# Reordering the projection, convolution and gate work of a gated delta layer

**Profile.** One profiled execution on the slowest core, in us unless ns is written; L12 is line 12 of the kernel. 1 busy time (PEld: TensorE's weight loads), 2 busy tenths in 40 slices (PEclk: granted clock), 3 DMA queues, 4 the chain that ended last, 5 costly groups with the idle time before them and its releaser, 6 DMA issues. The chain is left out here.

```text
span 1546.8 us, 31192 instructions
## 1 busy us (share of the span) xinstructions
PE 1343.9 (87%) x12873; PEld 755.9 (49%) x12881; DVE 919.5 (59%) x2130; ACT 675.9 (44%) x972; POOL 312.0 (20%) x394
## 2 busy tenths in 40 slices
PE   7999997995532995798999989999789999989999
PEld 3355544552422874363555545436235555555436
DVE  3899965746884236665999945333445565535431
ACT  5587785645230202644777772111434444352110
POOL 4340440000326003005100000110333434210110
PEclk9999998998555697999999998999679999998999
DMA  3222200000314000003222030000300000000000
GB/s 89 59 42 62 61 2 32 1 12 1 102 41 78 2 5 0 15 1 59 42 34 43 14 100 1 0 9 0 62 10 16 14 17 14 9 1 0 1 0 28
DMA packets 51807, 41.64 MB, mean 27 GB/s; under 512 B 26497, under 2 KB 41970, under 8 KB 51666
## 3 DMA queue, kind: packets, MB, share of 16 engines
q1 hardware_dynamic: 51666, 39.65, 11.9%
HBM read 20.33 MB, written 3.43 MB: 15 GB/s over the span
## 5 line engine op out<-in xcount | busy, mean ns | idle before, releaser
L586 DVE TENSOR_REDUCE row_max_pieces<-psum 128x1 f32<-128x512 f32 (+3 forms) x672 | 407.2, 647 | 123.0 <-PE psum L481 120.8
L685 ACT ACTIVATE probs<-psum 128x1024 f32<-128x1024 f32 (+7 forms) x384 | 343.8, 900 | 217.8 <-PE psum L481 217.4
L535 PE MATMUL psum<-probs,v_ones 128*32 128x256 f32 (+1 forms) x2688 | 239.2, 376 | 8.6 <-POOL probs L470 4.2
L481 PE MATMUL psum<-q_all,k_head 97*32 97x512 f32 (+3 forms) x1536 | 192.3, 492 | 3.5 <-issue 3.5
L481 PE MATMUL psum<-k_stack,q_stack 96*32 96x512 bf16 x2048 | 162.6, 387 | 5.4 <-DVE row_max_pieces L586 3.1
L481 PE MATMUL psum<-q_stack,k_stack 97*32 97x512 bf16 x2048 | 160.7, 384 | 0.0
L535 PEld LDWEIGHTS psum<-probs,v_ones 128*32 128x32 f32 x2688 | 88.3, 109 | 85.3 <-POOL probs L470 21.2
L481 PE MATMUL psum<-k_head_bf,q_all_bf 80*32 80x512 bf16 (+3 forms) x768 | 96.1, 346 | 4.7 <-ACT k_head L2218 3.3
L481 PEld LDWEIGHTS psum<-q_all,k_head 97*32 97x32 f32 x1536 | 78.8, 110 | 34.2 <-issue 8.4
L481 PEld LDWEIGHTS psum<-k_stack,q_stack 96*32 96x32 bf16 x2048 | 58.1, 97 | 72.1 <-DVE row_max_pieces L586 20.4
L481 PEld LDWEIGHTS psum<-q_stack,k_stack 97*32 97x32 bf16 x2048 | 59.2, 97 | 51.0 <-ACT probs L685 3.7
(11 more groups left out here) (324 smaller groups left out, 2106.6 us busy)
## 6 DMA issues: line engine op xcount, KB each, us to landing
q_stack<-arena SPq DMA_DIRECT2D x32, 96.0 KB, 2.7
k_stack<-arena SPq DMA_DIRECT2D x32, 96.0 KB, 2.7
arena<-gd_g_sums SPq DMA_DIRECT2D x6, 512.0 KB, 5.8
q_stack<-arena SPq DMA_DIRECT2D x32, 64.0 KB, 2.3
k_stack<-arena SPq DMA_DIRECT2D x32, 64.0 KB, 2.3
x_tokens<-in_x SPq DMA_DIRECT2D x4, 256.0 KB, 3.7
k_stack<-arena SPq DMA_DIRECT2D x32, 32.0 KB, 2.3
q_stack<-arena SPq DMA_DIRECT2D x32, 32.0 KB, 2.0
```

Of the source, the lines that this page charges most:

```text
L481: last = pe.matmul(o[j:j + 32], by[:, j:j + 32], rows, **flags)
L535: last = pe.matmul(psum[32 * g:32 * g + VW, PVB, a - g * D:D], V[:, c, h, :], pr[:, n % PB, a:(g + 1) * D], start=(c == 0), stop=(c == (2 ...
L586: last = dve.reduce_max(mx[:, h % 2, qt, i:i + 1], o[:, 0:plain], AX.X)
L685: act.activation(pr[:, n % PB, q_from(c):], psum[:, 2 * (n % 2):2 * (n % 2) + 2, :].rearrange("p a n -> p (a n)")[:, q_from(c):], ACT.Exp, ...
```

**Starting point.**

| what | us |
|---|---|
| time, median of 3 runs | 1552.69 (1548.49 to 1552.86) |
| the profiled execution: time | 1548.49 |
| its span | 1546.8 |
| busy in the span: TensorE matmul | 1343.9 (87%) |
| busy in the span: VectorE | 919.5 (59%) |
| busy in the span: ScalarE | 675.9 (44%) |
| mean granted TensorE clock | 0.903 of full speed |

**Reference program.**

```python
def short_conv(x, w):                 # w has 4 taps per feature
    K = w.shape[1]
    xp = jnp.pad(x, ((0, 0), (K - 1, 0), (0, 0)))
    y = sum((xp[:, i:i + x.shape[1], :] * w[:, i] for i in range(K)))
    return jax.nn.silu(y)
...
q = short_conv(hidden_states @ Wq, conv_wq).reshape(b, t, NUM_HEADS, HEAD_K)
k = short_conv(hidden_states @ Wk, conv_wk).reshape(b, t, NUM_HEADS, HEAD_K)
v = short_conv(hidden_states @ Wv, conv_wv).reshape(b, t, NUM_HEADS, HEAD_V)
beta = jax.nn.sigmoid(hidden_states @ Wb)
g = -jnp.exp(A_log) * jax.nn.softplus(hidden_states @ Wa + dt_bias)
o = gated_delta_rule(q, k, v, g, beta)
gate = (hidden_states @ Wg).reshape(b, t, NUM_HEADS, HEAD_V)
o = o * jax.lax.rsqrt(jnp.mean(o * o, -1, keepdims=True) + EPS) * norm_weight
o = o * jax.nn.silu(gate)
return o.reshape(b, t, VALUE_DIM) @ Wo
```

**Modification.** Each engine's list gets another order. On TensorE the order in a round was projection f, gates of this round, turn f-1; now it is projection f, turn f-1, gates f. On ScalarE it was silu f-1, tap f, gate silus, copies of f-1; now it is tap f, silu f-1, copies of f-1, gate silu f. VectorE copies the columns of gate block f-1 behind the convolution of block f. The gate blocks lay two in the first round, one in each of the next four and two behind the last; now there is one in each of the seven rounds and one behind them. No instruction is added or left out.

```diff
--- before.py
+++ after.py
@@ -1135,7 +1135,6 @@
                     proj, tapped, conv = sem("proj"), sem("tap"), sem("conv")
                     silu, turned, kept = sem("silu"), sem("turned"), sem("kept")
                     gate_in, gate_out, ab_out = sem("gate_in"), sem("gate_out"), sem("ab_out")
-                    GATES = ((0, 1), (2,), (3,), (4,), (5,), (), (6, 7))
                     tri_made = sem("tri")
 
                     def loads(sp):
@@ -1198,10 +1197,11 @@
                             for f in range(NF + 1):
                                 if f < NF:
                                     project(f)
-                                for t in GATES[f]:
-                                    gates(t)
                                 if f >= 1:
                                     turn(f - 1)
+                                gates(f)
+                            for t in range(NF + 1, NT):
+                                gates(t)
 
                         @block.scalar
                         def _(act):
@@ -1211,23 +1211,23 @@
 
                             act.wait_ge(loaded, 16 * 5)
                             for f in range(NF + 1):
-                                if f >= 1:
-                                    act.wait_ge(conv, (TAPS - 1) * f)
-                                    act.activation(Y[:, f - 1, :], Y[:, f - 1, :], ACT.Silu).then_inc(silu, 1)
                                 if f < NF:
                                     act.wait_ge(proj, f + 1)
                                     act.activation(Y[:, f, :], psum[:, 2 * (f % 2):2 * (f % 2) + 2, :
                                                                     ].rearrange("p a n -> p (a n)"),
                                                    ACT.Copy, scale=cw[:, f, TAPS - 1:TAPS]).then_inc(tapped, 1)
-                                for t in GATES[f]:
-                                    gate(t)
                                 if f >= 1:
+                                    act.wait_ge(conv, (TAPS - 1) * f)
+                                    act.activation(Y[:, f - 1, :], Y[:, f - 1, :], ACT.Silu).then_inc(silu, 1)
                                     for half in range(NH2):
                                         n = 2 * (f - 1) + half
                                         act.wait_ge(turned, n + 1)
                                         act.activation(YT[:, 4 * half:4 * half + 4, (f - 1) * P:f * P],
                                                        psum[:, 4 + n % 2, :].rearrange("p (t n) -> p t n", t=4),
                                                        ACT.Copy).then_inc(kept, 1)
+                                gate(f)
+                            for t in range(NF + 1, NT):
+                                gate(t)
 
                         @block.vector
                         def _(dve):
@@ -1245,9 +1245,9 @@
                                     dve.scalar_tensor_tensor(Y[:, f, i:], src[:, 0:S - i],
                                                              cw[:, f, TAPS - 1 - i:TAPS - i], Y[:, f, i:],
                                                              ALU.mult, ALU.add).then_inc(conv, 1)
-                                for t in GATES[f]:
-                                    keep_ab(t)
-                            for t in GATES[NF]:
+                                if f >= 1:
+                                    keep_ab(f - 1)
+                            for t in range(NF - 1, NT):
                                 keep_ab(t)
 
 
```

**Effect.** The edit cost 0.86% of the run time.

| | kernel before | kernel after |
|---|---|---|
| time, median of 5 runs, us | 1551.75 (1548.35 to 1552.86) | 1562.20 (1556.35 to 1567.48) |
| ratio to before, 95% interval | | 1.0086 (1.0059 to 1.0112) |
| the profiled execution: span, us | 1546.8 | 1567.1 |
| the stage, first projection to the next stage's table load, us | 44.49 (327.47 to 371.96) | 58.65 (326.54 to 385.19) |
| mean granted TensorE clock | 0.903 | 0.901 |

The account below looks back on a forecast made before the run. The prediction took a serial chain over ScalarE and TensorE to bound each round of the stage at 8.0 us. Four rounds 8.0, start -1.3 and tail 2.6 gave 9.3; 1552.7 + 9.3 = 1562.0 us, range 1556 to 1567 us.

Parts of the forecast that it names:

- The round: Projection, handoff, tap, silu, turn and gates run in series: 8.0 us against 6.05, about 8.0 us over four rounds.
- The start: Block 1 starts 1.3 us earlier, as one gate product, not two, lies ahead of its projection.
- The tail: At the stage's end two gate products and their silus follow the last turn: about 2.6 us more.
- The sum of these: Over the stage, 8.0 - 1.3 + 2.6 = 9.3 us slower.
- The clock: TensorE's granted clock should stay at its upper level in the stage; no loss counted, more if it fell.
- The strongest way to the other side: Silu runs while TensorE projects; TensorE's 5.64 us sets the round: about 1552 us; within 0.3% had chance 0.10.
- The way out of the stage: All engines meet at the stage's end, so the 9.3 us loss passes through whole.

**Why the prediction was right, and where steps of it missed.**

The kernel became slower by 13.3 us (9.2 to 17.4), and its stage by 14.2 us. The main cause: the two new orders together close a ring. ScalarE does the tap of block f before the silu of f-1, TensorE turns f-1 only after that silu, multiplies the gates after the turn, and projects f+1 last. Every part now waits for the one before it, and a round takes 8.01 us at the upper clock where it took 6.05. Over four rounds that is 7.8 of the 14.2 us; TensorE's clock, which fell in that ring, and a longer last round make up the rest. With ScalarE's order alone put back the round was 6.06 us; with TensorE's alone put back it was 6.68 us. The gain of one and that of the other, 1.95 and 1.33 us, add up to more than the 1.96 us lost, so most of the loss needs both: with one of the new orders alone a round costs 0.01 or 0.63 us more than before, not 1.96. Their stages were still 4.5 and 6.2 us longer than the 44.49 us before, mostly in the tail, behind the last convolution.

- The round. The prediction summed projection 3.60, handoff 0.1, tap 1.0, silu 1.1, turn 0.87 and gates 1.33 us to 8.0 us. Of the four rounds from block 1 to block 5 the first and last measured 8.01 us, and all four did once two matmuls put into each of TensorE's waits held its clock up. The step held.
- The start. The prediction let block 1 start 1.3 us earlier because one gate product, not two, lies ahead of its projection. The size held: from the first projection to the second convolution it took 11.89 us in place of 13.20. The reason was only half of it. With one gate product there but ScalarE's old order it took 13.37 us, and 13.42 with TensorE's old order too. With ScalarE's new order and TensorE's old one it took 11.88. The tap had to leave its place behind the silu as well.
- The tail. It said 2.6 us for two gate products and their silus behind the last turn. With the clock held up the tail, from the start of the last convolution to the stage's end, grew from 7.10 to 9.90 us, 2.8.
- The sum of these, 9.3 us, is what the stage grew by with the clock held up: 53.79 against 44.49 us. The four rounds gave 7.8 us where 8.0 were forecast, and the tail gave back the difference.
- The clock. The prediction said that TensorE's granted clock should stay at its upper level, as its work per round is spaced but not gone. This step failed. In each round TensorE idles 2.15 us before the turn, and behind the second, third and fifth of these waits its clock was low for a stretch: the two middle rounds took 9.7 us, the gate product up to 2.85 us in place of 1.50, and the granted clock of the 5 us windows there was 0.82 to 0.84. That cost 35.42 - 32.03 = 3.4 us in the rounds and 11.34 - 9.90 = 1.4 us in the tail, where a slow gate product held ScalarE from the last silu. Two matmuls put into each wait, whose result nobody reads, made the stage 4.9 us shorter; one of 128 columns in place of the two of 512 gave nothing back. Two traces of the kernel after and one with the small matmul in it show the same rounds.
- The strongest way to the other side, that the silu finds its place while TensorE projects, didn't happen: on ScalarE's list the tap stands ahead of it and waits for that very projection. VectorE, on which the silu waits too, had finished its convolution by then; it idled 4.0 to 5.7 us a round.
- The way out of the stage. The prediction said that all engines meet at the stage's end and so the loss passes through whole. The traces show otherwise: from there to the first fill of `t_inverse_transposed` the same 165 matmuls and what goes with them took 68.88 us in place of 72.40, at a mean granted clock of 0.60 in place of 0.51. Of 14.2 us of loss 10.6 were left at that point.

So the total is 14.2 us of stage: -1.3 start, +7.8 ring, +2.8 tail, +4.9 clock. That the forecast of 1562.0 us met the median of 1562.2 is luck. The kernel before ran at 1551.75 us and not 1552.69, the five executions of the kernel after lie between 1556.35 and 1567.48 us, and by the ratio the loss was 4.0 us over the 9.3 forecast (the interval only just holds 9.3). The clock's part of the stage, 4.9 us, is of the size of that gap, but 3.5 us came back just behind the stage, and the timed loss also holds later stages that I can't account for.

The Trainium skill, on the page "TensorE: Matmul & The Clock Gate" in the section "HAM oscillation — how this bites in real kernels", tells of a matmul kernel whose waits between bursts of matmuls throttle TensorE's clock again and again, and advises to restructure the loop so that TensorE stays warm. The trace agrees in kind: bursts of 5.9 us and more with 2.15 us between them had 5 us windows at 0.82 to 0.84, and 1.00 with the wait filled. The waits of that section are longer than these and are for DMA. The Trainium skill, "Perfetto Trace Analysis", section "Optimization Strategy", says to find the gaps on the engine that one optimizes for, and then the semaphore that each of them waits on. Here TensorE was the busiest engine, with 5.64 us of work in a 6.05 us round before the change. Its new gap of 2.15 us ahead of the turn, ended by a silu, names both faulty places.

**What to carry to other kernels.**

Before swapping two items on an in-order engine, write the round as a ring over all engines: what each item waits for and what it keeps waiting. The swap was to remove a wait of 2.05 us a round on VectorE; it put a serial chain of 8.0 us in its place, in which VectorE waited 4.0 us, and the rows of the kernel before were enough to add it up. Add the clock as a term of its own when the new order leaves TensorE a gap in each round, as a third of the stage's 14.2 us came from there; and look at the last round apart, because what was hidden under the next round has nothing to hide under. Don't take a loss to the end of the program unchanged: here a quarter of it came back in the 70 us behind the stage.

**What the runs showed of the hardware that I had not expected.**

- TensorE's clock fell with waits of only 2.15 us ahead of each turn. With 1.93 us of waiting it fell the same; with 0.43 us, and with 0.82 us where the gates had been put back ahead of the turn, it stayed up during the rounds. What lies between wasn't tried.
- The wait alone doesn't tell what follows. Behind the first and fourth of the five waits of 2.15 us the gate product ran in 1.50 us, and in the kernel before TensorE idled 2.29 us ahead of its last turn and did it in 1.09 us. With the gates back ahead of the turn, a wait of 2.08 us at the end was followed by a gate product of 2.98 us.
- The fall was the same in two traces of the kernel after and in one with a matmul of 128 columns added, down to the rounds: 8.0, 9.7, 9.7, 8.0 us. It isn't noise that a median averages out.
- A change in one stage went with another clock in the next. The work behind the stage, with its 165 matmuls, took 72.40 us at a granted clock of 0.51 in the kernel before, 68.88 and 68.94 us at 0.60 in two traces of the kernel after, and 70.28 us at 0.56 with the wait filled. What in the stage decides this isn't shown.
- More matmuls made the stage shorter: 53.79 us against 58.65.
